# Two graph attentions and a dense mixture of experts: exponentials kept in PSUM, three accumulator banks instead of four, PE's and VectorE's order changed around them

### What is the reference?

```python
# attention (layer 0; layer 1 has one head, its score also an edge term)
e = leaky_relu(a_src[src] + a_dst[dst], NEG_SLOPE)
m = segment_max(e, dst)
e = exp(e - m[dst])
msg = (e / segment_sum(e, dst)[dst])[:, :, None] * h[src]
out = segment_sum(msg, dst)
# dense experts (all 8)
w = softmax(mean(x, 0) @ Wr + br)
h = relu(bn(x @ W1 + b1)); h = relu(bn(h @ W2 + b2))
y = einsum("bfed,fe->bfd", h @ Wo + bo, w)
```

### What does the change do?

The exponentials go to a PSUM tile `w_ps` in bank 7 and not to SBUF; in layer 0 ScalarE writes them a second time into the rows' weight column, where the matmul reads them. VectorE's scaling reads them from PSUM. ScalarE takes them ahead of the first placing. Bank 7 is no longer an accumulator: three banks are used in turn, and PE waits for the merge of three units back. PE forms V ahead of the second unit's sum and Xe ahead of the fourth's. In the dense experts VectorE normalises the next group's shares ahead of collecting expert 4's output and not behind it.

```diff
-                wt = sb(p + "wt", [P, RING, Q, H], F32, sc)
+            w_ps = bank[7][:, 0:QH].rearrange("p (q h) -> p q h", h=H)
-            def sum_bank(u):
-                return bank[(4, 5, 1, 7)[u % 4]]
+            def sum_bank(r, k, u):
+                return bank[(4, 5, 1)[((r - k) % RING * U + u) % 3]]
@@ tensor, sums(k, u)
-                            if u >= 4 or late(i, k + 1):
-                                after(pe, p + "acc", i * U - k * U + (u - 3))
+                            if u >= 3 or late(i, k + 1):
+                                after(pe, p + "acc", i * U - k * U + (u - 2))
@@ tensor, slot
                         sums(2, 0)
-                        sums(2, 1)
                         if one:
...
                             mm_.then_inc(S(p + "V"), 1)
+                        sums(2, 1)
                         spread(2)
                         spread(3)
                         sums(2, 2)
-                        sums(2, 3)
                         if one:
...
                             mm_.then_inc(S(p + "Xe"), 1)
+                        sums(2, 3)
@@ scalar, slot
+                        if two:
+                            act.wait_ge(S(p + "te"), i - 1)
+                            if l == 0:
+                                nc.scalar.activation(G[:, r2, :, :].rearrange("p q (h w) -> p q h w", h=H)[:, :, :, DH], te[:, :, :], ACT.Exp)
+                            nc.scalar.activation(w_ps, te[:, :, :], ACT.Exp).then_inc(S(p + "w"), 1)
                         place(0)
                         lower(3, U - 2)
                         hit(0)
-                        if two:
-                            act.wait_ge(S(p + "te"), i - 1)
-                            to = wt[:, r2, :, :] if l == 1 else G[:, r2, :, :].rearrange("p q (h w) -> p q h w", h=H)[:, :, :, DH]
-                            nc.scalar.activation(to, te[:, :, :], ACT.Exp).then_inc(S(p + "w"), 1)
@@ vector, scale(v_)
-                                ins = nc.vector.tensor_tensor(g[:, :, 0:DH], g[:, :, 0:DH], g[:, :, DH:W].broadcast_to([P, CP * H, DH]), ALU.mult)
+                                w = w_ps[:, at, :].rearrange("p q h -> p (q h)").unsqueeze(2).broadcast_to([P, CP * H, DH])
+                                ins = nc.vector.tensor_tensor(g[:, :, 0:DH], g[:, :, 0:DH], w, ALU.mult)
...
-                                ins = nc.vector.tensor_tensor(M[:, turn(r, 2, v_), :, :], MB[:, r2, at, :], wt[:, r2, at, :].broadcast_to([P, CP, TN]), ALU.mult)
+                                ins = nc.vector.tensor_tensor(M[:, turn(r, 2, v_), :, :], MB[:, r2, at, :], w_ps[:, at, :].broadcast_to([P, CP, TN]), ALU.mult)
@@ dense experts, vector, slot
                         for e in range(NX):
+                            if follows(i) and e == 5:
+                                normal_shares(i + 1, 1 - r)
                             if e or late(i, 1):
                                 collect(i if e else i - 1, r if e else 1 - r, i * NX + e - 1, (e - 1) % NX)
...
-                                if e == 5:
-                                    normal_shares(i + 1, 1 - r)
```

More of the change, by code:

```diff
@@ L714, in sums @@
                                 left = MB[:, rk, q, :] if l == 0 else M[:, turn(r, k, u // 2), q % CP, :]
-                                mm_ = nc.tensor.matmul(sum_bank(u)[0:TN, 0:HW], left, G[:, rk, q, :], start=(c == 0), stop=(c == C - 1))
+                                mm_ = nc.tensor.matmul(sum_bank(r, k, u)[0:TN, 0:HW], left, G[:, rk, q, :], start=(c == 0), stop=(c == C - 1))
                             mm_.then_inc(S(p + "summed"), 1)
@@ L912, in merge @@
                                 at = acc[:, bass.ds(j * HW, HW)]
-                                ins = nc.vector.tensor_tensor(at, at, sum_bank(u)[0:TN, 0:HW], ALU.add)
+                                ins = nc.vector.tensor_tensor(at, at, sum_bank(r, k, u)[0:TN, 0:HW], ALU.add)
                             else:
@@ L919, in merge @@
                                     at = acc[:, bass.ds(j * HW + h * W, W)]
-                                    ins = nc.vector.scalar_tensor_tensor(at, at, c1[:, rk, u, h:h + 1], sum_bank(u)[0:TN, h * W:(h + 1) * W],
+                                    ins = nc.vector.scalar_tensor_tensor(at, at, c1[:, rk, u, h:h + 1], sum_bank(r, k, u)[0:TN, h * W:(h + 1) * W],
                                                                          ALU.mult, ALU.add)
```

### What did one profiled run look like?

The page is one execution under the profiler, slowest core; times in us unless marked ns, Lnnn a source line. Parts: engine busy times, 40 slices in busy tenths (PEclk is TensorE's granted clock), DMA queues, the critical chain, the costliest instruction groups (busy, mean ns, idle before and its releaser), DMA issues. The chain is left out here.

```text
span 4748.1 us, 73243 instructions
## 1 busy us (share of the span) xinstructions
PE 3401.8 (72%) x16240; PEld 2620.6 (55%) x16241; DVE 2688.4 (57%) x8451; ACT 1539.8 (32%) x4325; POOL 2214.1 (47%) x2095
## 2 busy tenths in 40 slices
PE   5267667665776768884467766666558999999999
PEld 3144444444444557773245444444436888888887
DVE  7478888788887775555455556655555412222121
ACT  2233333333332203331133333333333333333333
POOL 0377777777776013227577777777750000000000
PEclk9676776777667559996667788888878999999999
DMA  3333333333336214443344444444461000000000
GB/s 100 80 95 93 94 94 95 95 94 94 93 94 78 90 34 158 157 132 102 95 105 106 106 105 105 106 106 105 106 84 57 7 5 6 4 6 6 4 7 7
DMA packets 382578, 369.58 MB, mean 78 GB/s; under 512 B 249324, under 2 KB 309388, under 8 KB 382242
## 3 DMA queue, kind: packets, MB, share of 16 engines
q0 software_dynamic: 107072, 272.84, 23.1%
q1 hardware_dynamic: 272774, 92.39, 8.1%
q10 hardware_dynamic: 2396, 0.84, 0.1%
HBM read 324.13 MB, written 41.59 MB: 77 GB/s over the span
## 5 line engine op out<-in xcount | busy, mean ns | idle before, releaser
L682 POOL DMA_INDIRECT g_G<-rows,g_pack x1856 | 1959.6, 1056 | 782.1 <-issue 496.4
L715 PE MATMUL bank<-g_G,g_MB 128*125 128x260 f32 x1856 | 718.4, 551 | 145.4 <-DVE acc L920 143.2
L786 ACT ACTIVATE g_mt_d<-bank,unode 125x256 bf16<-125x256 f32 x928 | 384.9, 465 | 898.5 <-PE bank L700 898.4
L715 PE MATMUL bank<-g_G,g_M 128*125 128x257 f32 x1856 | 612.8, 489 | 84.9 <-DVE acc L920 84.1
L715 PEld LDWEIGHTS bank<-g_G,g_MB 128*125 128x125 f32 x1856 | 486.4, 277 | 337.3 <-DVE g_G L935 152.0
L920 DVE SCALAR_TENSOR_TENSOR acc<-acc,g_c,bank 125x65 f32 (+1 forms) x2320 | 619.0, 316 | 88.9 <-DVE acc L920 83.3
L1360 DVE SCALAR_TENSOR_TENSOR X<-bank,e_cw,X 125x256 f32 (+1 forms) x400 | 175.2, 479 | 842.9 <-PE bank L1186 842.9
L1256 ACT ACTIVATE e_h<-bank,e_bi_c,e_sc_c 128x250 f32<-128x250 f32 x800 | 404.2, 556 | 556.8 <-PE bank L1177 419.7
L715 PEld LDWEIGHTS bank<-g_G,g_M 128*125 128x125 f32 x1856 | 441.4, 249 | 223.8 <-DVE g_M L938 89.6
L935 DVE TENSOR_TENSOR g_G<-g_G 128x1024 f32<-128x1024 f32 x232 | 283.1, 1221 | 191.4 <-ACT g_G L828 191.4
L1186 PE MATMUL bank<-e_w,e_h 128*125 128x256 f32 x1600 | 377.9, 379 | 3.1 <-ACT e_h L1256 3.1
(11 more groups left out here) (302 smaller groups left out, 4194.6 us busy)
## 6 DMA issues: line engine op xcount, KB each, us to landing
g_G<-rows,g_pack POOLq DMA_INDIRECT x1856
acc<-in_edge_attr SPq DMA_DIRECT2D x50, 531.2 KB
g_pack<-edge_pack SPq DMA_DIRECT2D x928, 2.0 KB
g_drow<-edge_dst SPq DMA_DIRECT2D x928, 1.0 KB
expert_out<-x_y SPq DMA_DIRECT2D x54, 256.0 KB
g_qe<-edge_q SPq DMA_DIRECT2D x464, 1.0 KB
rows<-acc SPq DMA_DIRECT2D x25, 253.9 KB
rows<-n_T SPq DMA_DIRECT2D x25, 251.0 KB
```

The lines of the kernel that those rows point to most:

```text
L682: nc.gpsimd.indirect_dma_start(G[:, r, q, :], None, rows_d[l], bass.IndirectOffsetOnAxis(ap=pack[:, r, q, 0:1], axis=0)).then_inc(S(p + f" ...
L715: mm_ = nc.tensor.matmul(sum_bank(u)[0:TN, 0:HW], left, G[:, rk, q, :], start=(c == 0), stop=(c == C - 1))
L786: ins = nc.scalar.activation(mt_d[:, v_ % 2, k * C:(k + 1) * C, :], bank[2 + v_ % 2][0:TN, k * UE:(k + 1) * UE].rearrange("p (e c) -> p c ...
```

### What were the times without the change?

| what | value |
|---|---|
| time, median of 3 runs (lowest to highest) | 4750.13 us (4743.02 to 4752.1) |
| the profiled execution, its span | 4749.81 us, 4748.1 us |
| busy share: PE, VectorE (DVE), ScalarE (ACT), GpSimd (POOL) | 72%, 57%, 32%, 47% |
| gathers of both attentions (L682) | 1856, 1056 ns each |
| scaling in layer 0 (L935), in layer 1 (L938) | 232 of 1221 ns, 232 of 671 ns |
| VectorE waiting for the exponential (L935 behind L828), 200 to 1400 us | 167.0 us, 51 times |

### Faster or slower?

New time over old: 0.9598, so faster.

The changed kernel takes 4555.99 us (median of 4 runs, 4554.51 to 4561.11) against 4747.86 us before (4743.02 to 4752.1) on the same chip: a ratio of 0.9598, with a 95% interval of 0.9581 to 0.9615, or 192 us less.

A forecast was written before the change was run, and what follows sets the result against it. It took both attentions as bound by GpSimd issuing gathers and the dense experts by PE. Terms: 4750 - 120 - 13 - 38 + 10 = 4589 us, 8 times in 10 between 4550 and 4660 us.

The forecast's parts named there:

- The scalings' hold: First attention: gathers held by two-SBUF-operand scalings cost 2.1 us a slot; reading PSUM saves 58 x 2.1 = 120 us.
- the comparisons: First attention: the four shorter incidence comparisons, unchanged, cover the rest of the 2.9 us a slot of gather excess.
- The second attention, 13 us forecast: Second attention: half the gather excess of 0.45 us a slot goes, 58 x 0.22 = 13 us saved.
- The dense experts, 38 us forecast: Dense experts, bound by PE: shares normalised earlier remove each group's 1.6 us transpose wait, 24 x 1.6 = 38 us.
- Ten microseconds for the three banks: Three banks lengthen PE's waits for merges; 5.5 us a slot of room should take that, but 10 us is added.
- the earlier exponential: Attentions: saves VectorE's 3.3 us wait a slot, keeping its 17.9 us of work under the new slot of about 21 us.
- the strongest way to a slower kernel: Both attentions: PE and VectorE wait in a circle longer than GpSimd's, one microsecond a slot more: 4828 us; slower 0.04.

### Why was the prediction right, and where its sizes were off?

**The main cause.** The attentions are paced by GpSimd, which issues 16 gathers a slot, and a gather that starts while VectorE multiplies or compares two SBUF inputs ends later by about what is left of that instruction. With the exponentials in PSUM the scaling has one SBUF input and holds nothing: in the first attention the mean gather went from 1.131 to 0.980 us and the stretch from first to last gather from 1335.1 to 1189.4 us, 146 of the 192 us. The time by which all gathers of that stage exceed 0.947 us fell by 146.3 us, which is the whole of it. With the operand alone put back into SBUF the kernel took 4694.31 us and that stage 1322.6 us. The Trainium skill, page "SBUF — State Buffer", section "SBUF: two separate sides", says that VectorE and GpSimd share one pair of SBUF ports as an exclusive lock, which a VectorE instruction with two SBUF inputs takes against a GpSimd operation that reads SBUF, while "the other fully blocks". For the gathers the trace agrees: 1.81 us beside such a scaling, 0.95 us beside one that reads PSUM. For VectorE it hardly does: a scaling that starts well inside a gather takes 1.22 us as ever, and one that starts together with a gather loses at most 0.08 us (1.298 us); none waits for a whole gather.

**The scalings' hold, given as 2.1 us a slot, 120 us in all: right in kind and size, too small as the gain of the first attention.** Over the stage the scalings held gathers for 124.1 us (2.16 us a slot in the middle of it), and that went. The gain was 145.7 us because the comparisons, which the prediction took as unchanged, held less too: 49.8 us before and 28.1 us after. Their instruction is the same; what changed is when gathers start against them.

**The second attention, 13 us forecast: missed; it gained 1.5 us.** The prediction let half of the excess go. The scalings' share did go (17.2 of 28.0 us over the stage), but the comparisons' hold grew from 9.5 to 26.3 us, so the excess stayed at 26.7 us. With the comparisons' operand in PSUM as well the excess vanished and that stage shortened by 26.6 us, so GpSimd did pace it.

**The dense experts, 38 us forecast: right.** The prediction took PE's wait of 1.6 us in 24 groups as gone. The stage got 41.1 us shorter, and 38.9 us with that part of the change alone, which took 4713.43 us in all against 4758.19. The shares now lie ready 2.5 us before PE transposes them.

**Ten microseconds for the three banks: not paid in this combination, but the step that weighed them was thin.** It said that PE's waits for rows, given as 5.5 us a slot, would take the longer waits for merges (one wait of 59.8 us was averaged in; without it they were 4.4 us, and are 1.0 us now), and named the earlier exponential only as what keeps VectorE's work under the slot. That this came out is in part luck: the runs show that without the early exponential three banks turn the gain into a loss. With the PSUM operand and three banks but the exponential behind the first placing, the kernel took 4811.48 us: held gathers were rare, and PE, VectorE and ScalarE waited for each other in a circle of 23.3 us a slot. The prediction had named such a circle as the strongest way to a slower kernel (4828 us), but put it down to the fourth unit's sum behind Xe; here it came from the late exponential. With the early exponential added the kernel took 4621.07 us (both attentions as in the full change, 1189.6 and 1186.5 us); with PE's new order added instead, 4851.4 us. In the attentions of the profiled execution the new order gives nothing that shows beside the early exponential. In the medians a rest stays open: 132 us gained with neither the order nor the moved shares, and 45 us by the shares alone, make 177 of the 192 us; the 15 us between are about what the intervals of the three ratios leave uncertain.

**How the parts combine.** In the first attention the PSUM operand with three banks and a late exponential costs 22.7 us, the early exponential with three banks and the new order but no PSUM operand brings 12.5 us, and all together bring 145.7 us. The PSUM operand with three banks and the early exponential, without the new order, brings 145.5 us. Neither the hold alone nor the circle alone explains the result: taking the hold away pays in full only where the circle stays shorter than GpSimd's 16 gathers. It is now barely shorter there: when the comparisons too read PSUM, at the price of one more small VectorE instruction and a wait, the first attention became 14.3 us longer and GpSimd waited up to 1.9 us for PE's sums, while the second got 26.6 us shorter.

### What carries over to other kernels?

Where GpSimd issues indirect DMAs back to back, sum the time of its instructions over the shortest one and look at which VectorE instruction ends with each long one; if both inputs of that instruction lie in SBUF, moving one to PSUM is worth a try: it freed the gathers here, and VectorE's own time hardly showed it (a scaling took 1221 ns before, 1210 after). What the PSUM tile takes away, here an accumulator bank, can close a circle between the other engines that costs more than the hold did. Find first what those engines would wait for, here the exponential that stood behind work which depended on the merges, and move that. A removed hold may return through another instruction with two SBUF inputs, as VectorE's instructions shift against the gathers, so take the count over all of them.

### What did the runs show of the hardware that was not expected?

- The hold acts almost one way here: the gather is lengthened, up to 1.995 us where 0.942 us is the shortest, and VectorE hardly at all. Of the 232 scalings of layer 0 in the kernel before, ten took 1.234 to 1.298 us and not 1.22; each of these began within 0.04 us of the start of a gather, before or after it, and that gather took its usual time. With the PSUM operand none took over 1.222 us. The longest:

```profile
745.53 1.30 DVE L935 TENSOR_TENSOR g_G<-g_G 128x1024 f32<-128x1024 f32 x1 [4.07 <-ACT g_G L828]
745.57 0.94 POOL L682 DMA_INDIRECT g_G<-rows,g_pack  x1 [0.30 <-issue]
```

- It strikes a gather that starts inside the VectorE instruction, not one already under way: in the kernel before, a comparison from 711.67 to 712.34 us began 0.66 us into a gather, which took 0.95 us; the next gather, from 712.26 us, with 0.08 us of it left, took 0.95 us too. The excess is about what is left of the VectorE instruction less 0.13 us: with 0.37 us of a scaling left a gather took 0.24 us more, with 1.12 us left 0.99 us more. Where a second comparison follows the first at once, the gather is held through both: with 0.24 us of the first left it took 0.83 us more.
- The merges (one input in SBUF, a bank, and a pointer scalar in SBUF) are harmless: 178 gathers in 480 us of the changed kernel started inside them and took their usual time.
- PE's granted clock in the second attention fell from 0.81 before to 0.75 in the changed kernel and its PE busy time rose from 258.67 to 262.19 us in 400 us, with 313 gathers against 312: the slower PE cost nothing in this stage, which GpSimd paces.
